# Splitting the input of the triangle projections into high and low parts: which engines do it

## The diff under test

ScalarE makes the high part with an Identity activation with a bias of 1, between its sigmoids of h = 0 and of h = 1. VectorE, at the place where it rounded, makes the low part in one scalar_tensor_tensor, (y + 1) - high. GpSimd keeps only the first values of the semaphores, and the buffer between its two instructions is gone. ScalarE's loop over the chunks is cut so that the last four stand apart.

```diff
+    c["one"] = np.ones((P, 1))
...
-                    with pool.Fori(0, NCH // 4) as c4:
-                        for four in range(4):
-                            c, par = 4 * c4 + four, four % 2
-                            pool.wait_ge(s.pj_high, c + 1)
-                            pool.sem_inc(s.pj_begun, 1)
-                            pool.tensor_scalar(lowered[:, par], high[:, four].bitcast(F32), -1.0, 1.0, ALU.add, ALU.mult) \
-                                .then_inc(s.pj_lowered, 1)
-                            pool.wait_ge(s.pj_lowered, c + 1)
-                            pool.tensor_tensor(low[:, four].rearrange("p (r n) -> p r n", r=ROWS), rows(y, c),
-                                               lowered[:, par].rearrange("p (r n) -> p r n", r=ROWS), ALU.subtract).then_inc(s.pj_low, 1)
...
-                    def rounded(c, four):
-                        dve.wait_ge(s.pj_graw, c + 1)
-                        dve.tensor_scalar(high[:, four].rearrange("p (r n) -> p r n", r=ROWS), rows(y, c), 1.0, None, ALU.add)                            .then_inc(s.pj_high, 1)
+                    def remainder(c, four):
+                        dve.wait_ge(s.pj_high, c + 1)
+                        dve.scalar_tensor_tensor(out=low[:, four].rearrange("p (r n) -> p r n", r=ROWS), in0=rows(y, c), scalar=1.0,
+                                                 in1=high[:, four].rearrange("p (r n) -> p r n", r=ROWS),
+                                                 op0=ALU.add, op1=ALU.subtract).then_inc(s.pj_low, 1)
...
                             if ahead and h == 0:
-                                rounded(c + 2, (four + 2) % 4)
+                                remainder(c + 2, (four + 2) % 4)
...
-                    with act.Fori(0, NCH // 4) as c4:
+                    def rounded(c, four):
+                        act.wait_ge(s.pj_graw, c + 1)
+                        act.activation(high[:, four].rearrange("p (r n) -> p r n", r=ROWS), rows(y, c), ACT.Identity,
+                                       bias=k["one"][:, 0:1]).then_inc(s.pj_high, 1)
+
+                    for c in range(2):
+                        rounded(c, c)
+
+                    def four_chunks(c4, final):
                         for four in range(4):
                             c, par = 4 * c4 + four, four % 2
                             for h in range(2):
+                                if h and not (final and four >= 2):
+                                    rounded(c + 2, (four + 2) % 4)
                                 act.wait_ge(s.pj_mul, 2 * c + h + 1)
                                 act.wait_ge(s.pj_raw, 2 * c + h + 1)
...
+                    with act.Fori(0, NCH // 4 - 1) as c4:
+                        four_chunks(c4, False)
+                    four_chunks(NCH // 4 - 1, True)
```

More of the change, by code:

```diff
@@ L1871, in triangle @@
             m, "weights nz_mean nz_square nz_var nz_log nz_rs nz_done "
-               "pj_high pj_begun pj_lowered pj_low pj_raw pj_graw pj_sig pj_gate pj_mul "
+               "pj_high pj_low pj_raw pj_graw pj_sig pj_gate pj_mul "
                "tt_prod tt_done "
@@ L2073, in buf @@
                 return phase.enter_context(nc.sbuf_tensor(f"{name}_pj_{label}", shape, F32))
-            g_st, lowered = buf("g", [P, 2, CH]), buf("lowered", [P, 2, CH])
+            g_st = buf("g", [P, 2, CH])
             high, low = (phase.enter_context(nc.sbuf_tensor(f"{name}_pj_{n}", [P, 4, CH], F32R)) for n in ("high", "low"))
@@ L2138, in chunk @@
                             if ahead and h == 0:
-                                rounded(c + 2, (four + 2) % 4)
+                                remainder(c + 2, (four + 2) % 4)
                     for c in range(2):
-                        rounded(c, c)
+                        remainder(c, c)
                     with dve.Fori(0, NCH // 4 - 1) as c4:
```

## What the kernel has to compute

```python
def _L2_conv_ref(x, ...):
    xn = layer_norm(x, norm_a, norm_b)
    left = (xn @ Wl + bl) * sigmoid(xn @ Wlg + blg)
    right = (xn @ Wr + br) * sigmoid(xn @ Wrg + brg)
    out_gate = sigmoid(xn @ Wog + bog)
    out = einsum('bkjd,bkid->bijd', left, right) / n
    out = layer_norm(out, on_a, on_b) * out_gate
    return out @ Wo + bo

x = x + _L2_conv_ref(_gn(x), ...)
x = x + _L3_conv_ref(_gn(x), ...)
```

## Where the time went without the edit

| | layer 2 (first) | layer 3 (second) |
|---|---|---|
| projections, about | 1743 to 1857 us | 2109 to 2212 us |
| one chunk, from gate to gate | 3.12 us | 2.96 us |
| GpSimd, low part (L2100), mean | 1557 ns | 1296 ns |
| GpSimd, lowering (L2097), mean | 627 ns | 620 ns |
| ScalarE idle ahead of the sigmoids of h = 1 | 0.65 us | 0.51 us |

### Its profile

How to read it: one execution, slowest core, us unless ns; L and a number is a source line. 1 busy time by engine, 2 the same in 40 slices (tenths; PEclk the granted TensorE clock), 3 DMA queues, 4 the chain that set the end, 5 groups by cost and what they waited for, 6 DMA issues and landing times. The chain is left out here.

```text
span 2377.7 us, 51544 instructions
## 1 busy us (share of the span) xinstructions
PE 1851.4 (78%) x14100; PEld 1386.1 (58%) x14100; DVE 1671.5 (70%) x4126; ACT 1558.8 (66%) x3843; POOL 595.9 (25%) x653
## 2 busy tenths in 40 slices
PE   3999638677778999999979699000878887689898
PEld 2666427677766999999557477000346633246643
DVE  5777787799966888887445477776568388357446
ACT  2777413377778888887757487764766564576776
POOL 1555241155520000000600000033246421136411
PEclk9999869799999999999989799555999999799999
DMA  4000100300000000000000011432212133222057
GB/s 160 1 0 0 55 0 0 142 1 0 0 1 0 1 0 0 0 0 1 0 1 0 14 66 62 128 97 64 111 75 84 49 124 124 82 88 89 30 181 243
DMA packets 65010, 123.37 MB, mean 52 GB/s; under 512 B 10673, under 2 KB 13745, under 8 KB 63281
## 3 DMA queue, kind: packets, MB, share of 16 engines
q1 hardware_dynamic: 60624, 121.51, 14.7%
q10 hardware_dynamic: 4320, 1.09, 0.2%
HBM read 63.85 MB, written 58.72 MB: 52 GB/s over the span
## 5 line engine op out<-in xcount | busy, mean ns | idle before, releaser
L1369 PE MATMUL bank<-l_pt,X 128*128 128x128 f32 x2176 | 265.7, 275 | 0.0
L1303 DVE SCALAR_TENSOR_TENSOR X<-X 128x256 f32<-128x256 f32 x544 | 227.2, 479 | 45.8 <-ACT X L1332 45.7
L1369 PEld LDWEIGHTS bank<-l_pt,X 128*128 128x128 f32 x2176 | 254.3, 192 | 0.0
L1332 ACT ACTIVATE X<-X 128x256 f32 (+1 forms) x544 | 231.9, 500 | 3.3 <-PEq L1184 3.3
L1482 ACT ACTIVATE l_q<-X,l_pt 128x128 f32 (+1 forms) x384 | 157.2, 482 | 31.9 <-POOL l_q L1736 20.6
L1119 PE MATMUL bank<-X,l_q 128*128 128x128 f32 x1280 | 158.3, 280 | 12.6 <-DVE l_q L1040 10.5
L1119 PEld LDWEIGHTS bank<-X,l_q 128*128 128x128 f32 x1280 | 149.7, 194 | 15.4 <-DVE l_q L1040 10.8
L1411 POOL TENSOR_TENSOR Y<-Y,X 128x512 f32 x32 | 39.9, 1267 | 465.3 <-ACT X L1446 465.3
L1040 DVE SCALAR_TENSOR_TENSOR l_q<-X,l_q 128x256 f32<-128x256 f32 x288 | 148.1, 576 | 3.3 <-ACT l_q L1145 3.3
L2115 PE MATMUL bank<-l_ws_parts,l_pj_high 64*128 64x256 f32 x1024 | 126.7, 307 | 29.6 <-POOL l_pj_low L2100 13.3
L1358 PE MATMUL bank<-c_eye,X 128*128 128x128 f32 x1088 | 142.9, 275 | 5.6 <-DVE X L1303 5.6
(11 more groups left out here) (307 smaller groups left out, 5101.8 us busy)
## 6 DMA issues: line engine op xcount, KB each, us to landing
chunks_kept<-l_nz_x SPq DMA_DIRECT2D x64, 256.0 KB, 2.0
gates_kept<-l_pj_g SPq DMA_DIRECT2D x64, 256.0 KB, 2.0
l_ot_x<-chunks_kept SPq DMA_DIRECT2D x64, 256.0 KB, 3.4
l_ot_g<-gates_kept SPq DMA_DIRECT2D x64, 256.0 KB, 3.8
X<-in_x SPq DMA_DIRECT2D x4, 2048.0 KB, 14.4
x_kept<-Y SPq DMA_DIRECT2D x8, 1024.0 KB, 10.6
chunks_kept<-l_q SPq DMA_DIRECT2D x32, 256.0 KB, 2.0
l_q<-chunks_kept SPq DMA_DIRECT2D x32, 256.0 KB, 2.6
```

Source lines behind the costliest of these rows:

```text
L1303: last = dve.scalar_tensor_tensor(out=values[:, g % 2, n, :], in0=t.xs_flat[:, ds(2 * p + 1, 1), :].rearrange("p a n -> p (a n)"), scalar= ...
L1332: ins = act.activation(values[:, g % 2, n, :], t.xs_flat[:, ds(2 * p, 1), :].rearrange("p a n -> p (a n)"), ACT.Identity, scale=t.v[:, ds( ...
L1369: mm = pe.matmul(m.ps[4 + 2 * par + b][:, 0:N], v_sb[:, g % 2, b, n * P:(n + 1) * P], t.pt[:, b, 4 * g + n, :], start=(g == 0 and n == 0), ...
```

## A guess before measuring

The prediction took the handing round between TensorE, ScalarE's sigmoid and VectorE's products, a loop of two chunks, as the bound. With +3 us in each layer and under 1 us saved in filling, 2381 + 5 = 2386 us, range 2378 to 2393 us.

## Timing with the edit

Run time stayed within half a per cent, up by 0.39%.

The kernel after took 2390.98 us (2390.43 to 2397.39) beside 2379.86 us (2378.34 to 2385.82) for the kernel before in the same comparison. The ratio is 1.0039, with a 95% interval of 1.0027 to 1.0052, so it is slower, by about 9 us by the ratio and by 11 us by the medians. The profiled span grew from 2377.7 to 2389.0 us, by 11.3 us.

What follows compares the result with a forecast made beforehand.

Steps and rivals of the forecast that it cites:

- slower as the likeliest outcome: Whole kernel: slower given a chance of 0.45, within 0.2% 0.40, faster 0.15.
- GpSimd hardly binds: Two-chunk loop: removing GpSimd's work uncovers another wait, giving back at most about 0.1 us in layer 2, nothing in layer 3.
- Filling the pipeline saves under 1 us: Pipeline filling: the change was to save less than 1 us of the whole kernel there.
- VectorE's new instruction costs 0.25 to 0.3 us more: Between VectorE's two groups of products: longer than the old rounding by +0.25 to +0.3 us a chunk, paid in the loop.
- 0.1 us of slack: Layer 3's two-chunk loop: slack taken off VectorE's +0.3 us before halving, leaving +0.1 us a chunk.
- ScalarE's added 0.62 us: Ahead of ScalarE's second sigmoid: fits gaps of 0.65 and 0.51 us, but for about 0.1 us in layer 3.
- +3 us for layer 2: Layer 2's 32 chunks: (+0.28 - 0.1) / 2 = +0.09 us each, from VectorE's longer instruction less GpSimd's work.
- +3 us for layer 3: Layer 3: (+0.3 - 0.1 of slack) / 2 = +0.1 us a chunk, from VectorE's longer instruction.

## Afterwards

### Why the prediction was right about the direction, and which term it missed

The main cause of the slowdown is that both pieces of work that the change handed out landed between VectorE's two groups of products, in the loop that sets the pace, while the GpSimd work that it took away was all but hidden in that loop. The chunks are the time from the first to the last product of the output gate in a layer; in layer 2 they grew from 98.2 to 105.7 us and in layer 3 from 92.0 to 96.1 us. One chunk in the middle of them grew from 3.14 to 3.40 us in layer 2 and from 2.95 to 3.05 us in layer 3. The parts, each from one run that changed it alone (the second and the third line against the kernel before without GpSimd's work; whole chunks, then one chunk in the middle):

| | layer 2 | one chunk | layer 3 | one chunk |
|---|---|---|---|---|
| GpSimd's two instructions left out | -1.7 us | -0.04 us | +0.9 us | 0.00 us |
| VectorE's two-source instruction for its one-source one | +4.6 us | +0.15 us | +2.7 us | +0.10 us |
| ScalarE's rounding, VectorE's instruction as before | +4.9 us | +0.15 us | -0.1 us | 0.00 us |
| before to after, measured | +7.5 us | +0.26 us | +4.1 us | +0.09 us |

The three lines add up to 7.8 and 3.5 us, and to 0.26 and 0.10 us a chunk (the chunk times are subtracted before they are rounded). The whole chunks of layer 3 also hold up to about 1 us of TensorE's slow clock at their start, which falls differently in each run.

The loop runs over two chunks. VectorE's second group of products frees its banks, TensorE fills them again, makes the gate and then the first half of the chunk after that, ScalarE takes the sigmoid of it, and VectorE's first group of products follows, with the way from there to its second group. That way is passed once in two chunks. It is read as the time from the start of VectorE's last product of the first group to its first product of the second, and it grew from 0.95 to 1.46 us in layer 2 and from 0.60 to 0.82 us in layer 3 (means over 26 to 29 chunks). Half of this is 0.26 and 0.11 us, which is what one chunk grew by.

The kernel went from 2379.86 to 2390.98 us, ratio 1.0039 (1.0027 to 1.0052). It was forecast at 2386 us, 2378 to 2393 us, with slower as the likeliest outcome.

Point by point, each with what was forecast first:

- GpSimd hardly binds, and taking its work out gives at most 0.1 us in two chunks in layer 2 and nothing in layer 3. This held for the loop: with that work alone left out, a chunk lost 0.04 us in layer 2 and nothing in layer 3. Most of the 0.04 us is VectorE's own rounding, which took 738 ns in place of 807 with GpSimd idle; half of that is 0.03 us a chunk. It did not hold for the kernel, which took 2376.52 us beside 2383.16 us (ratio 0.9974), because TensorE's first product came 2.8 us earlier in layer 2 and 2.3 us earlier in layer 3.
- Filling the pipeline saves under 1 us. The filling is the time from the load of the sigmoid table, with which ScalarE begins the projections, to the first gate product. The forecast is true of it (6.6 to 6.5 us, 5.8 to 5.8 us), but by luck: it is the difference of two larger terms that I did not work out. Leaving out GpSimd's work shortened the filling by 6.1 us in the two layers together. With ScalarE's rounding it grew again by 5.4 us, as the first rounding stands behind ScalarE's table load of 1.28 us, and one rounding and VectorE's instruction stand ahead of TensorE.
- VectorE's new instruction costs 0.25 to 0.3 us more, and a loop of two chunks pays it once. Right in mechanism and in size. It was 0.27 us longer in both layers (1078 against 807 ns, 680 against 413 ns). Half of it is 0.14 us a chunk, and the two-source instruction alone added 0.15 us a chunk in layer 2 and 0.10 us in layer 3, where 0.1 us of slack was forecast. The Trainium skill, page "DVE: opcode table, instruction layouts, handler registers and perf-mode slots", section 7, says that a one-source instruction can run at two elements a cycle on fp32 while a two-source one needs 16-bit operands for that. The 413 and 680 ns on contiguous rows agree with it in direction.
- ScalarE's added 0.62 us fits the gaps of 0.65 and 0.51 us ahead of its second sigmoid. This is the step that failed, in layer 2, and in two ways. I took the price from an activation on contiguous data, and the rounding reads strided rows there: 1.21 us. And I held it against the wrong wait. What waits for the rounding is VectorE's new instruction: it started 0.45 to 0.49 us after the start of the last product, and 0.21 to 0.23 us after it in the kernel before. That is about 0.25 us later in every chunk, and the loop passes that point in one chunk of two: 0.25 / 2 = 0.13 us a chunk, or 4 us in 32. With ScalarE's rounding and VectorE's old instruction, layer 2 grew by 4.9 us, 0.15 us a chunk, and layer 3 by nothing. There the rounding took 0.73 us, more than the 0.51 us gap, and cost nothing in the loop, since it ended 0.25 us or more before VectorE wanted it. With contiguous rows for ScalarE in layer 2, the instruction took 725 ns, VectorE's idle time ahead of its new instruction went from 3.0 to 0.0 us, a chunk took 3.26 us in place of 3.40, and the kernel took 2387.07 us, ratio 1.0016 in place of 1.0039.
- The sum had +3 us for layer 2 and +3 us for layer 3 from VectorE and GpSimd. The runs give 4.6 - 1.7 = 2.9 us and 2.7 + 0.9 = 3.6 us. What was missing is ScalarE's 4.9 us. The forecast was +5 us, and the kernel became slower by 9 us by the ratio and by 11 us by the medians.

ScalarE's long rounding also delays its own second sigmoid. The trace of the kernel after speaks against this as a second path of the loss: in the 29 chunks of layer 2 between 1750 and 1850 us the second sigmoid had ended 0.38 to 0.61 us before the product that needs it, which stood behind VectorE's own instruction, and ScalarE then waited for TensorE ahead of its next sigmoid (0.28 us in the chunk at 1803.24 us). No run delays the sigmoid alone. What stays open is how much of the loss a rounding ahead of the first sigmoid, or ahead of the table load, would give back; neither was built.

### What to carry to other kernels

An instruction is moved onto another engine at the price that it has there with its own access pattern; a group of the same size on contiguous data is no price for a strided one. An engine with idle time has room for work only if the result is ready when the loop asks for it, so compare the end of the moved instruction with the start of the one that waits, not the sum of the gaps. A helper engine whose work is hidden in the steady state can still set the filling of the pipeline, which is read from the first chunk and not from the loop.

### What the runs showed of the hardware

An Identity activation of 128x512 elements from SBUF took 725 ns on contiguous rows and 1214 ns where neighbouring elements of a partition lie 512 bytes apart, (1214 - 725) / 512 = 0.96 ns an element more. VectorE's one-source instruction went from 414 to 738 ns by the same with GpSimd idle, 0.63 ns an element, and its two-source one from 679 to 1046 ns, 0.72 ns an element. The Trainium skill, page "ScalarE: Activation LUTs", section "What ACT_TABLE_LOAD costs", gives about 280 ns + 0.833 ns an element for an activation with a bias tensor. My estimate from that page for 512 elements is 707 ns; the contiguous rows agree at 725 ns, and the strided ones, at 1214 ns, do not. The page "SBUF — State Buffer" of the Trainium skill, section "Door 1: The DMA port swizzle", speaks of lines of 16 bytes and a penalty when each access goes to a new one. The longer times on strided rows agree in direction.

What another engine does at the same time shows on strided rows. VectorE's one-source instruction took 738 ns in layer 2 with GpSimd idle and ScalarE not reading Y, 774 ns with ScalarE reading strided rows of Y, and 807 ns with GpSimd making the low part, where single ones took 0.73 to 0.95 us; on the contiguous rows of layer 3 it took 413 ns with GpSimd at work and 414 ns without. The two-source instruction took 1046 ns in layer 2 with GpSimd idle and ScalarE not reading Y, 1050 ns with ScalarE reading contiguous rows of X, and 1078 ns with ScalarE reading strided rows of Y. No run here takes the cause apart.
